# Waits that stand alone: a counter that nobody reads, raised behind 33 waits of a graph-network kernel

## The chip, the cores and the metric

The kernel runs on one core of a Trainium2 chip. The core has five engines with an instruction queue each: TensorE (PE in the profile; its weight loads stand as PEld), VectorE (DVE), ScalarE (ACT), GpSimd (POOL) and SyncE (SP), which here only issues DMAs. The engines synchronize by semaphores. The metric is the device time of one execution in microseconds (us), the median of the runs. A median of 3 runs of the kernel before is 5971.02 us.

## The reference

The input is a graph with 6250 nodes of 128 features and 106250 directed edges, sorted by destination. Four layers follow each other, each in the form "normalise, relu, layer, add to x":

```python
h = jnp.maximum(_layernorm(x, axis=-1), 0.0)
x = x + _L0_gnn_ref(h, ...)   # attention over the edges, 8 heads, typed weights
h = jnp.maximum(_layernorm(x, axis=-1), 0.0)
x = x + _L1_gnn_ref(h, src, dst)                 # degree-normalised sum of neighbours
h = jnp.maximum(_layernorm(x, axis=-1), 0.0)
x = x + _L2_gnn_ref(h, edge_index, edge_attr_128, ...)   # sigmoid gates by edge
h = jnp.maximum(_layernorm(x, axis=-1), 0.0)
x = x + _L3_gnn_ref(h, edge_index, ...)          # mean of neighbours, two matmuls, norm, gelu
```

What costs time in each is `x[src]`, a gather of one row for each edge, and `segment_sum(..., dst)`, a sum of the edges of each node.

## The kernel before

Edges are handled in tiles of 128 and in quads of 4 tiles. For each tile GpSimd issues one indirect DMA that gathers 128 rows from a table in DRAM by the source indices. VectorE makes a one-hot matrix (`S`) of destinations within a block of 128 nodes, TensorE multiplies it with the rows (line 1042, into `PSA`), and VectorE adds the product to the line of the block in an accumulator held on the chip (line 1583, `ACCR`; its address comes from a register). Everything is unrolled: there are no loops on the chip.

There are four stages with gathers, in this order: *scores and messages* (layer 0, the gathers of `pool_gathers(pool, 0, ...)`), *degree* (layer 1), *gated* (layer 2) and *mean* (layer 3, line 877). The gathered rows lie in a ring `G` of 4 quads (scores, gated) or 8 quads (degree, mean). GpSimd waits at the first gather of a quad until the quad that used this part of the ring was consumed (`rows_read`, line 805; in the scores stage also `mv_stored`, line 808).

Beside the stream of quads runs the stream of *turns*: when the last edges of a block of nodes are through, a short chain of steps finishes that block on all engines (statistics, normalisation, a matmul, a store), 57 turns in a stage, a turn every two or four quads. On VectorE a turn's steps hang on each other through one semaphore: `TurnChain` counts each step and waits for the count before the next. A block's number is only known on the chip, so each step first loads it into a register (`turn_block`, `whole_block`: the rows TENSOR_LOAD and, for the address sum, FUSED_REGOPS).

The places that the change touches are `pool_gathers` and the loop of line 877 on GpSimd; `sp_mixed`, `sp_edge_rows`, `sp_results` and `sp_layer0` on SyncE, which issue the row loads, the store of `G` to `mvd` (line 951), the load of `mvd` (line 946) and the stores of turns; the turn steps of ScalarE (lines 1294 to 1310, 1417, 1450); and the turn steps of VectorE (lines 1535 to 1550, 1633, 2156, 2157, 2187, 2206).

Of the kernel before, what the change touches and what calls it, by code (L numbers as in the profile page):

```python
# [86 lines left out]
def build(nc, sz, a):  # L87
# [4 lines left out]
    with ctx:  # L92
# [595 lines left out]
        def sp_proj(sp, n):  # L688
            s = proj[n]

            def step(b, r):
# [5 lines left out]
                if isinstance(b, int) and b == PLAN_LOADED:  # L697
# [23 lines left out]
                                              "rows_normed", "gelu_out", "rows_final")}  # L721
        MIX_STEPS = 4
# [96 lines left out]
        def _(pool):  # L819
# [14 lines left out]
            pool.wait_ge(planned, WINDOWS_KNOWN)  # L834
            for c in range(NC):
# [35 lines left out]
            for q in range(WLIVE):  # L871
                slot = q % DEEP
                if q >= DEEP:
                    pool.wait_ge(ps[4]["agg_done"], q - DEEP + 1)
                for j in range(QUAD):
# [21 lines left out]
        def sp_edge_rows(sp):  # L897

            def step(i, u):
                q, slot, turn, v = at(i, u, 0)  # L900
                if live(q):
                    wait(sp, gated["pre_done"], q - RING + 1)
                    wait(sp, gated["far_known"], q - 1)
                    sp.dma_start(RELROW[:, v % 2, :], reld.rearrange("(q r) e -> q (r e)", r=QUAD)[bass.ds(q, 1), :]
# [3 lines left out]
                if q == LIVE + 6:  # L908
                    sp.wait_ge(ps[3]["agg_done"], LIVE)
                    sp.dma_start(BROWW, wholed).then_inc(rows_in, 16)  # L910
# [8 lines left out]
        def sp_results(sp):  # L919

            def store(t):
                sp.wait_ge(sage["rows_final"], t + 1)
                wait(sp, out_stored, t * 16)
                b = whole_block(sp, t, 1)
# [4 lines left out]
        def sp_layer0(sp):  # L929
# [3 lines left out]
            def row(q, slot):  # L933
                wait(sp, scored["st_made"], q - RING + 1)
                sp.dma_start(RELROW0[:, slot, :], relt.rearrange("(q r) e -> q (r e)", r=QUAD)[bass.ds(q, 1), :]
                             .to_broadcast([P, QUAD * P])).then_inc(row_loaded[slot], 16)

            def step(i, u, scores, messages):
# [4 lines left out]
                if messages and valid(q):  # L943
                    sp.wait_ge(mv_stored[slot], (turn + 1) * 16)
                    wait(sp, weighted["weighted"], q - RING + 1)
                    sp.dma_start(MV[:, slot, :, :].rearrange("p j d -> p (j d)"),
                                 mvd[bass.ds(q, 1), :, :].rearrange("o p f -> (o p) f")).then_inc(mv_loaded[slot], 16)
                q, slot, turn, _ = at(i, u, 0)
                if scores and valid(q):
                    sp.wait_ge(s["gathered"][slot], gathered_by(q, slot, turn))  # L950
                    sp.dma_start(mvd[bass.ds(q, 1), :, :].rearrange("o p (j d) -> (o p) j d", j=QUAD),
                                 G2[:, slot, :, D:2 * D]).then_inc(mv_stored[slot], 16)
            def step_and_store(i, u, scores, messages):

                step(i, u, scores, messages)
                if i * UNROLL + u == LATE_FROM + WHOLE_STORED_AT:
                    sp.wait_ge(planned, LAID_OUT)
                    with nc.allow_non_contiguous_dma(reason="single words"):
# [299 lines left out]
        def _(act):  # L1258
# [26 lines left out]
            def act_degree(act):  # L1285
# [3 lines left out]
                def step(i, u, hist):  # L1289
                    now = early_turn(i, u, 5, hist)  # L1290
                    if now:
                        t, r = now
                        act.wait_ge(t_["multiplied"], t + 1)
                        if not isinstance(t, int) or t >= 2:
                            act.wait_ge(mixed_out, (t - 1) * 16)
                        nc.scalar.copy(line_of(QT, turn_block(act, t)), PB[2 + r][:, 2 * D:3 * D])
# [8 lines left out]
                    if now:  # L1305
                        t, r = now
                        act.wait_ge(t_["factors"], t * 2 + 2)
                        if not isinstance(t, int) or t >= 2:
                            act.wait_ge(t_["multiplied"], t - 1)
                        nc.scalar.activation(HN[:, r, :], line_of(X, turn_block(act, t)), ACT.Relu, bias=TS[:, r, 9:10],  # L1310
# [90 lines left out]
            def step(i, u):  # L1401
# [13 lines left out]
                if now:  # L1415
                    t, r = now
                    act.wait_ge(settled["dve_step"], t * GATE_STEPS + GATE_FACTORS)
                    wait(act, rows_stored, t * 16)
                    b = turn_block(act, t)
# [9 lines left out]
            def step(i, u):  # L1429
# [19 lines left out]
                if now:  # L1449
                    t, r = now  # L1450
                    wait(act, s["sage_turned"], t - 1)
# [856 lines left out]
```

## Time and profile before

| | us |
|---|---|
| median of 3 runs | 5971.02 |
| the 3 runs | 5965.17, 5971.02, 5978.27 |
| the profiled execution, its own time | 5978.27 |
| its span, first to last instruction | 5976.5 |
| PE busy | 3147.5 (53%) |
| DVE busy | 3115.5 (52%) |
| ACT busy | 1482.0 (25%) |
| POOL busy | 3389.3 (57%) |

No engine is busy for even two thirds of the span, so shares of busy time tell little here; what is to be read is which wait ends last in each stage. In the rows below, "idle before" an instruction is put down to the engine that released it; "remote" is a release that the profile could not put down to an instruction, and "issue" is time in which the engine waited for nothing that the profile shows. Instructions that only wait or only set registers are not counted as busy; they have a `q` behind the engine's name.

### The profile page before, as it was taken

The page shows a single profiled execution, that of the slowest core. Times are in us where ns is not written, and L with a number is a line of the kernel's source. Part 1 is how long each engine was busy: PE and PEld are TensorE (multiplying, and loading weights), DVE is VectorE, ACT ScalarE, POOL GpSimd, SP SyncE. Part 2 cuts the span into 40 slices and gives each one's busy share as a digit, 9 for nine tenths or more (in the row PEclk, how much of TensorE's full clock was granted, in tenths as well). Part 3 has the DMA queues.
Part 4 walks back from the last instruction along what each step waited for, and adds up shares of the span by engine and source line. Part 5 has one row for each costly group of instructions (what it writes and reads, how often), then busy time and mean ns, then how long its engine had stood idle before and what let it go on. Part 6 is the DMA issues. An engine that isn't in the chain of part 4 may idle for free. (4 is left out here: it accounts for less than half of the span.)

```text
span 5976.5 us, 65859 instructions
## 1 busy us (share of the span) xinstructions
PE 3147.5 (53%) x15785; PEld 2580.1 (43%) x15785; DVE 3115.5 (52%) x8346; ACT 1482.0 (25%) x2846; POOL 3389.3 (57%) x3531
## 2 busy tenths in 40 slices
PE   6434444434454444444445777777778535443433
PEld 4333434334344333333333666666666434433332
DVE  6556655555587555544444555555555435433334
ACT  2222222222212000001112444444444311111112
POOL 2555655656521666666663555555555466666664
PEclk8666766667766555556667888889888755555556
DMA  3555665666641111112224555555555411111111
GB/s 88 143 159 162 171 177 164 173 170 171 176 114 39 45 46 47 46 51 57 58 57 81 139 140 139 139 141 142 140 138 144 83 48 49 50 50 49 50 49 39
DMA packets 533638, 615.94 MB, mean 103 GB/s; under 512 B 95885, under 2 KB 418126, under 8 KB 533264
## 3 DMA queue, kind: packets, MB, share of 16 engines
q0 software_dynamic: 141168, 347.22, 22.1%
q1 hardware_dynamic: 392096, 264.52, 16.8%
q8 instruction: 140, 2.29, 0.2%
q14 instruction: 234, 1.92, 0.1%
HBM read 527.32 MB, written 84.05 MB: 102 GB/s over the span
## 5 line engine op out<-in xcount | busy, mean ns | idle before, releaser
L813 POOL DMA_INDIRECT G<-tab,SRC x2640 | 2550.6, 966 | 1896.9 <-issue 756.6
L1583 DVE TENSOR_TENSOR ACCR<-ACCR,PSA 128x128 f32 (+2 forms) x3488 | 1112.8, 319 | 1333.0 <-remote 843.7
L1042 PE MATMUL PSA<-G,S 128*128 128x128 f32 x3326 | 762.1, 394 | 598.1 <-issue 394.8
L877 POOL DMA_INDIRECT G<-tab,MV x783 | 739.9, 945 | 379.2 <-issue 224.0
L1042 PEld LDWEIGHTS PSA<-G,S 128*128 128x128 f32 x3326 | 660.7, 291 | 670.0 <-issue 656.0
L1042 PE MATMUL PSA<-FLG,S 128*128 128x256 f32 x1760 | 527.0, 452 | 271.8 <-DVE FLG L2172 263.8
L1042 PEld LDWEIGHTS PSA<-FLG,S 128*128 128x128 f32 x1760 | 383.1, 224 | 482.1 <-DVE FLG L2172 362.4
L1183 PE MATMUL PB<-QTR,ST 128*128 x1792 | 341.8, 351 | 353.3 <-issue 148.4
L1183 PEld LDWEIGHTS PB<-QTR,ST 128*128 128x128 f32 x1792 | 301.1, 254 | 387.9 <-issue 386.7
L1566 DVE TENSOR_TENSOR S<-PB,REL 128x512 f32<-128x512 f32 x664 | 454.8, 685 | 5.8
L2172 DVE TENSOR_TENSOR FLG<-G,PB 128x512 f32<-128x512 f32 x220 | 150.3, 683 | 466.0 <-ACT PB L1408 416.3
L1042 PE MATMUL PSA<-SCR,S 128*128 128x137 f32 x1792 | 319.5, 333 | 17.5 <-DVE ACCR L1583 17.5
L1237 PEld LDWEIGHTS PB<-W,SCR 128*128 128x128 f32 x1760 | 275.1, 221 | 73.5 <-issue 40.4
L1042 PEld LDWEIGHTS PSA<-SCR,S 128*128 128x128 f32 x1792 | 295.8, 240 | 22.0 <-DVE SCR L2077 21.9
L1237 PE MATMUL PB<-W,SCR 128*128 128x128 f32 x1760 | 276.5, 303 | 47.4 <-issue 33.1
L1406 ACT ACTIVATE FLG<-PB 128x512 f32<-128x512 f32 x220 | 129.9, 590 | 646.4 <-remote 312.6
L1241 PE MATMUL PB<-QTR,ST 128*128 x1760 | 248.5, 287 | 7.1 <-issue 7.0
L1245 PE MATMUL PB<-G,ident 128*128 128x512 f32 x440 | 240.1, 620 | 11.0 <-issue 10.1
L1115 PE MATMUL PB<-SCR 128*128 128x50 bf16 x880 | 73.1, 216 | 318.0 <-issue 200.7
L1241 PEld LDWEIGHTS PB<-QTR,ST 128*128 128x128 f32 x1760 | 231.4, 205 | 9.0 <-issue 9.0
L1361 ACT COPY SCR<-SCR 128x32 f32<-128x32 f32 x224 | 49.0, 219 | 690.6 <-remote 487.5
L1103 PE MATMUL PB<-W,SCR 128*128 128x512 f32 x114 | 92.9, 910 | 220.9 <-ACT SCR L1303 202.7
(416 smaller groups left out, 4346.0 us busy)
## 6 DMA issues: line engine op xcount, KB each, us to landing
mvd<-G SPq DMA_DIRECT2D x224, 256.0 KB
MV<-mvd SPq DMA_DIRECT2D x224, 256.0 KB
SCR<-in_ea_t SPq DMA_DIRECT2D x880, 64.0 KB
G<-tab,SRC POOLq DMA_INDIRECT x2640
S<-relt SPq DMA_DIRECT2D x224, 128.0 KB
SCR<-reld SPq DMA_DIRECT2D x220, 128.0 KB
G<-tab,MV POOLq DMA_INDIRECT x783
tab<-SCR SPq DMA_DIRECT2D x57, 128.0 KB
```

The costliest lines, as they stand in the source:

```text
L813: nc.gpsimd.indirect_dma_start(out=rows[:, slot, j, :], out_offset=None, in_=table, in_offset=bass.IndirectOffsetOnAxis(ap=SRC[:, k:k + 1] ...
L877: nc.gpsimd.indirect_dma_start(out=whole_rows(q, j), out_offset=None, in_=tab1, in_offset=bass.IndirectOffsetOnAxis(ap=SRCALL[:, k:k + 1], ...
L1042: last = nc.tensor.matmul((PSA if banks is None else banks)[:, par, j, 0:width], S[:, slot, j, :], rhs(j), start=True, stop=True)
L1103: nc.tensor.matmul(PB[2 + r][:, :], HNT[:, r, :], W[:, 0:4 * D], start=True, stop=False, skip_group_check=True)
L1183: last = nc.tensor.matmul(QD[v % 2][:, j, :], ST[:, v % 2, j, :], QT[:, bass.ds(blocks[j], 1), :].rearrange("p o d -> p (o d)"), start=Tru ...
L1237: nc.tensor.matmul(QD[v % 2][:, j, :], EA[:, slot, j, :], W[:, 4 * D:5 * D], start=j == 0, stop=False, skip_group_check=True)
L1241: nc.tensor.matmul(QD[v % 2][:, j, :], ST[:, v % 2, j, :], QT[:, bass.ds(blocks[j], 1), :].rearrange("p o d -> p (o d)"), start=False, sto ...
L1245: nc.tensor.matmul(QD[v % 2], ident[:, :], G2[:, slot, :, 0:D], start=False, stop=True, skip_group_check=True).then_inc(s["pre_done"], 1)
L1406: nc.scalar.activation(RHS[:, v % 2, :, D:2 * D], QD[v % 2], ACT.Sigmoid).then_inc(s["gate_done"], 1)
L1566: return v_.tensor_tensor(S[:, slot, :, :], bc(IOTAP, [P, QUAD, P], 1), rel[:, bass.ds(q * QUAD, QUAD)].unsqueeze(2).to_broadcast([P, QUAD ...
L1583: v_.tensor_tensor(rows, rows, banks[:, par, j, 0:width], ALU.add).then_inc(s["rows_added"], 1)
L2172: v_.tensor_tensor(RHS[:, v % 2, :, 0:D], G2[:, slot, :, D:2 * D], GATEP, ALU.mult).then_inc(s["multiplied"], 1)
```

## The change

A new semaphore `may_go` is raised by one, by the engine's own queue, at 33 places of the code, behind waits. No instruction waits for `may_go`. Some lines of the diff, one or two for each kind of place (the others have the same form):

```diff
+        may_go = sem("may_go")
...
                 if turn:
                     pool.wait_ge(rows_read[n], q - ring + 1)
                     if n == 0:
                         pool.wait_ge(mv_stored[slot], turn * 16)
+                    pool.sem_inc(may_go, 1)
...
             def store(t, r):
                 sp.wait_ge(mixed["staged"], t + 1)
+                sp.sem_inc(may_go, 1)
                 wait(sp, mixed_out, t * 16)
+                sp.sem_inc(may_go, 1)
                 b = turn_block(sp, t)
...
                     sp.wait_ge(s["gathered"][slot], gathered_by(q, slot, turn))
+                    sp.sem_inc(may_go, 1)
                     sp.dma_start(mvd[bass.ds(q, 1), :, :].rearrange("o p (j d) -> (o p) j d", j=QUAD),
...
                     dve.wait_ge(t_["staged"], t + 1)
+                    dve.sem_inc(may_go, 1)
                     dve.wait_ge(t_["rows_normed"], min(t + 3, TURNS_ALL) if isinstance(t, int) else t + 3)
+                    dve.sem_inc(may_go, 1)
                     wait(dve, t_["settled"], t)
+                    dve.sem_inc(may_go, 1)
...
             def turn_stats(c_, s, row, r):
                 c_(v_.bn_stats(TS[:, r, 0:6], row))
+                dve.sem_inc(may_go, 1)
                 c_(v_.bn_aggr(TS[:, r, 6:8], TS[:, r, 0:6]))
...
                 c_(v_.scalar_tensor_tensor(x_row, both[:, 0:D], OUTDEG[:, bass.ds(b, 1)], x_row, ALU.mult, ALU.add))
+                dve.sem_inc(may_go, 1)
                 c_(v_.tensor_scalar(both, both, 0.0, None, ALU.mult))
+                dve.sem_inc(may_go, 1)
                 turn_stats(c_, mixed, x_row, r)
```

| engine | before | after | added | where |
|---|---|---|---|---|
| GpSimd | 3760 | 4389 | 629 | one ahead of each quad of degree (212), gated (216), mean (200), one ahead of the window loads; none in scores |
| SyncE | 4068 | 5082 | 1014 | scores and messages 672, gated 219, turns and results 113, others |
| ScalarE | 4841 | 5009 | 168 | turns of degree 114, of mean 54 |
| VectorE | 16221 | 16899 | 678 | turns of degree (some 7 each), of gated (4 each), of mean (1 each) |
| TensorE | 12988 | 12988 | 0 | |

In the scores stage GpSimd already had two waits ahead of a quad, one on an EVENT_SEMAPHORE (line 808) and one on the gather; now both stand on one EVENT_SEMAPHORE, and the number of instructions stays.

No engine's other instructions change their order. What differs is where the waits stand. VectorE in a turn of the degree stage (staged, rows_normed, settled, rows_added and dve_step are semaphores), before:

```order
L766 TENSOR_LOAD FLG [waits settled_degree,rows_normed_degree,staged_degree]
L1539 ISA
L1539 TENSOR_TENSOR X<-X,PB3 128x128
L766 TENSOR_LOAD FLG [waits settled_degree,rows_normed_degree,rows_added_degree]
L2156 ISA x2
L2156 SCALAR_TENSOR_TENSOR X<-ACCR,OUTDEG,X 128x128
L2157 TENSOR_SCALAR ACCR<-ACCR 128x256 [waits dve_step_degree]
L1633 BN_STATS MASK<-X 128x6 [waits dve_step_degree]
L1634 BN_AGGR MASK<-MASK 128x2 [waits dve_step_degree]
```

and the same place of the changed kernel:

```order
L767 TENSOR_LOAD FLG [waits staged_degree,rows_normed_degree,settled_degree]
L1564 ISA
L1564 TENSOR_TENSOR X<-X,PB3 128x128
L767 TENSOR_LOAD FLG [waits rows_added_degree,rows_normed_degree,settled_degree]
L2185 ISA x2
L2185 SCALAR_TENSOR_TENSOR X<-ACCR,OUTDEG,X 128x128
L2187 TENSOR_SCALAR ACCR<-ACCR 128x256 [waits dve_step_degree]
L1661 BN_STATS MASK<-X 128x6 [waits dve_step_degree]
L1663 BN_AGGR MASK<-MASK 128x2 [waits dve_step_degree]
```

Nothing moved but the order of the waits: the three ahead of a TENSOR_LOAD are now met one after another in the order of the code, each by an EVENT_SEMAPHORE, and the waits of the last three rows, which rode on them, stand on EVENT_SEMAPHOREs ahead of them.

## Rows read from the trace of the kernel before

**Rows 1.** The span and the granted clock.
```profile
core 0: 5976.5 us, clock 0.695
```

**Rows 2.** Busy time by stage: scores, transition, degree (two halves), gated, mean.
```profile
core 0: us, PE busy (x) PEld busy (x) DVE busy (x) ACT busy (x) POOL busy (x), PEclk, DMA share, GB/s
240.00:1640.00 1400.00, 591.92 (x3406) 533.80 (x3405) 807.23 (x1912) 337.54 (x762) 816.70 (x814) 0.68 0.62 170
1940.00:2540.00 600.00, 274.64 (x1620) 222.98 (x1620) 328.65 (x914) 0.00 (x0) 394.31 (x417) 0.51 0.18 46
2540.00:3180.00 640.00, 287.38 (x1283) 219.87 (x1284) 280.36 (x926) 75.53 (x246) 418.24 (x444) 0.65 0.25 56
3240.00:4650.00 1410.00, 1105.73 (x5425) 876.34 (x5426) 750.80 (x1710) 656.32 (x1042) 797.51 (x841) 0.88 0.52 140
4690.00:5935.00 1245.00, 522.18 (x2255) 442.95 (x2254) 515.71 (x1671) 225.75 (x376) 795.64 (x842) 0.58 0.20 49
```

**Rows 3.** What GpSimd waited for (us, times, longest), 1940 to 3180: degree.
```profile
POOL G L813 <- issue: 243.2, 791, 1.9
POOL G L813 <- remote: 162.5, 58, 7.2
POOL G L813 <- PE PSA L1042: 18.4, 11, 3.3
```

**Rows 4.** The same, 4690 to 5935: mean.
```profile
POOL G L877 <- remote: 119.8, 42, 4.3
POOL G L877 <- PE PSA L1042: 35.4, 11, 3.9
```

**Rows 5.** GpSimd's instructions in time, 2206 to 2216: start, us, what, idle before.
```profile
2207.57 0.94 POOL L813 DMA_INDIRECT G<-tab,SRC  x1 [0.30 <-issue]
2208.82 0.94 POOL L813 DMA_INDIRECT G<-tab,SRC  x1 [0.30 <-issue]
2212.99 0.94 POOL L813 DMA_INDIRECT G<-tab,SRC  x1 [3.23 <-remote]
```

**Rows 6.** The same in the scores stage, 928 to 950.
```profile
929.01 1.36 POOL L813 DMA_INDIRECT G<-tab,SRC  x1 [1.93 <-DVE SCR L2070]
930.67 0.95 POOL L813 DMA_INDIRECT G<-tab,SRC  x1 [0.30 <-issue]
...
933.17 0.95 POOL L813 DMA_INDIRECT G<-tab,SRC  x1 [0.30 <-issue]
934.42 0.94 POOL L813 DMA_INDIRECT G<-tab,SRC  x1 [0.30 <-issue]
```

**Rows 7.** GpSimd's wait instructions of line 808 (duration ns, starts): all, and two alone.
```profile
L808 POOLq EVENT_SEMAPHORE  x216: 17/17/17, 189.3 to 1673.7; - x108
...
L808 POOLq EVENT_SEMAPHORE  x1: 17/17/17, 928.8 to 928.8; - x1
...
L808 POOLq EVENT_SEMAPHORE  x1: 17/17/17, 932.0 to 932.0; - x1
```

**Rows 8.** Gathers of scores, then of degree: busy us, mean ns, idle before.
```profile
L813 POOL DMA_INDIRECT G<-tab,SRC x814 | 816.7, 1003 | 581.7 <-DVE SCR L2070 351.9 <-issue 229.5 <-DMA mvd<-G 0.3
...
L813 POOL DMA_INDIRECT G<-tab,SRC x860 | 812.6, 945 | 424.0 <-issue 243.2 <-remote 162.5 <-PE PSA L1042 18.4
```

**Rows 9.** What the engines waited for, 3240 to 4650: gated.
```profile
POOL G L813 <- DVE FLG L2172: 363.5, 100, 6.8
...
DVE FLG L2172 <- ACT PB L1408: 390.6, 92, 24.1
...
PE PSA L1042 <- DVE FLG L2172: 244.7, 89, 9.0
```

**Rows 10.** VectorE's instructions in time, a turn of the gated stage, 3990 to 4004.
```profile
3994.00 0.29 DVE L2197 TENSOR_TENSOR ACCR<-ACCR  x1 [0.25 <-DVE ACCR L1583]
3994.43 0.29 DVE L2198 TENSOR_TENSOR X<-X,ACCR  x1
3994.76 0.69 DVE L1566 TENSOR_TENSOR S<-PB,REL 128x512 f32<-128x512 f32 x1
3999.10 0.69 DVE L2172 TENSOR_TENSOR FLG<-G,PB 128x512 f32<-128x512 f32 x1 [3.65 <-ACT PB L1408]
...
4002.45 0.29 DVE L1633 BATCH_NORM_STATS2 MASK<-X 128x6 f32 x1
4002.77 0.18 DVE L1634 BATCH_NORM_AGGREGATE MASK<-MASK 128x2 f32<-128x6 f32 x1
```

**Rows 11.** What GpSimd waited for, 240 to 1640: scores.
```profile
POOL G L813 <- DVE SCR L2070: 351.9, 62, 23.6
```

**Rows 12.** What SyncE's queue waited for, 240 to 1640.
```profile
SPq L951 <- DMA G<-tab,SRC: 396.1, 86, 8.0
SPq L935 <- ACT ST L1371: 119.6, 32, 22.1
SPq L84 <- DVE SCR L2077: 24.1, 33, 3.2
```

More of the change, by code:

```diff
@@ L834, in _ @@
             pool.wait_ge(planned, WINDOWS_KNOWN)
+            pool.sem_inc(may_go, 1)
             for c in range(NC):
@@ L874, in _ @@
                     pool.wait_ge(ps[4]["agg_done"], q - DEEP + 1)
+                    pool.sem_inc(may_go, 1)
                 for j in range(QUAD):
@@ L902, in step @@
                     wait(sp, gated["pre_done"], q - RING + 1)
+                    sp.sem_inc(may_go, 1)
                     wait(sp, gated["far_known"], q - 1)
+                    sp.sem_inc(may_go, 1)
                     sp.dma_start(RELROW[:, v % 2, :], reld.rearrange("(q r) e -> q (r e)", r=QUAD)[bass.ds(q, 1), :]
@@ L909, in step @@
                     sp.wait_ge(ps[3]["agg_done"], LIVE)
+                    sp.sem_inc(may_go, 1)
                     sp.dma_start(BROWW, wholed).then_inc(rows_in, 16)
@@ L922, in store @@
                 sp.wait_ge(sage["rows_final"], t + 1)
+                sp.sem_inc(may_go, 1)
                 wait(sp, out_stored, t * 16)
+                sp.sem_inc(may_go, 1)
                 b = whole_block(sp, t, 1)
@@ L934, in row @@
                 wait(sp, scored["st_made"], q - RING + 1)
+                sp.sem_inc(may_go, 1)
                 sp.dma_start(RELROW0[:, slot, :], relt.rearrange("(q r) e -> q (r e)", r=QUAD)[bass.ds(q, 1), :]
@@ L944, in step @@
                     sp.wait_ge(mv_stored[slot], (turn + 1) * 16)
+                    sp.sem_inc(may_go, 1)
                     wait(sp, weighted["weighted"], q - RING + 1)
+                    sp.sem_inc(may_go, 1)
                     sp.dma_start(MV[:, slot, :, :].rearrange("p j d -> p (j d)"),
@@ L950, in step @@
                     sp.wait_ge(s["gathered"][slot], gathered_by(q, slot, turn))
+                    sp.sem_inc(may_go, 1)
                     sp.dma_start(mvd[bass.ds(q, 1), :, :].rearrange("o p (j d) -> (o p) j d", j=QUAD),
@@ L957, in step_and_store @@
                     sp.wait_ge(planned, LAID_OUT)
+                    sp.sem_inc(may_go, 1)
                     with nc.allow_non_contiguous_dma(reason="single words"):
@@ L1293, in step @@
                         act.wait_ge(t_["multiplied"], t + 1)
+                        act.sem_inc(may_go, 1)
                         if not isinstance(t, int) or t >= 2:
                             act.wait_ge(mixed_out, (t - 1) * 16)
+                            act.sem_inc(may_go, 1)
                         nc.scalar.copy(line_of(QT, turn_block(act, t)), PB[2 + r][:, 2 * D:3 * D])
@@ L1307, in step @@
                         act.wait_ge(t_["factors"], t * 2 + 2)
+                        act.sem_inc(may_go, 1)
                         if not isinstance(t, int) or t >= 2:
                             act.wait_ge(t_["multiplied"], t - 1)
+                            act.sem_inc(may_go, 1)
                         nc.scalar.activation(HN[:, r, :], line_of(X, turn_block(act, t)), ACT.Relu, bias=TS[:, r, 9:10],
@@ L1418, in step @@
                     wait(act, rows_stored, t * 16)
+                    act.sem_inc(may_go, 1)
                     b = turn_block(act, t)
@@ L1451, in step @@
                     wait(act, s["sage_turned"], t - 1)
+                    act.sem_inc(may_go, 1)
                     nc.scalar.copy(MEANS[:, r, 1, :], line_of(H, whole_block(act, t))).then_inc(s["own_put"], 1)
@@ L1633, in turn_stats @@
                 c_(v_.bn_stats(TS[:, r, 0:6], row))
+                dve.sem_inc(may_go, 1)
                 c_(v_.bn_aggr(TS[:, r, 6:8], TS[:, r, 0:6]))
@@ L2156, in mix_stats @@
                 c_(v_.scalar_tensor_tensor(x_row, both[:, 0:D], OUTDEG[:, bass.ds(b, 1)], x_row, ALU.mult, ALU.add))
+                dve.sem_inc(may_go, 1)
                 c_(v_.tensor_scalar(both, both, 0.0, None, ALU.mult))
+                dve.sem_inc(may_go, 1)
                 turn_stats(c_, mixed, x_row, r)
@@ L2180, in step @@
                     turn_factors(chain(t, GATE_SPREAD), s_, t, r)
+                    dve.sem_inc(may_go, 1)
                 now = turn_at(i, u, 0)
@@ L2187, in step @@
                     c_(v_.tensor_scalar(both[:, D:2 * D], both[:, D:2 * D], 1e-6, None, ALU.max))
+                    dve.sem_inc(may_go, 1)
                     c_(v_.reciprocal(both[:, D:2 * D], both[:, D:2 * D]))
@@ L2206, in step @@
                     c_(v_.tensor_scalar(used, used, 0.0, None, ALU.mult))
+                    dve.sem_inc(may_go, 1)
                     turn_stats(c_, s_, line_of(X, b), r)
```

## The prediction

> **What bounds the kernel now.** I read the span and clock first [rows 1], then the busy time by stage [rows 2], then what GpSimd waits for in each stage [rows 3, 4, 9, 11], and then single instructions in time. The stages have different bounds. In degree GpSimd issues 417 gathers in 600 us and 444 in 640 us, 1.44 us each in both halves; in mean 842 in 1245 us, 1.48 us each [rows 2]. The first half of degree has no turns and the second has all of them (ACT goes from 0 to 75.53 us busy), and the price of a gather stays. So degree's pace hangs on the stream of gathers and not on how much the other engines have to do beside it. In time it is 0.94 us for a gather and 0.30 us to the next, 1.25 us from start to start, and now and then a stall, here of 3.23 us [rows 5]. The 69 stalls of degree sum to 180.9 us [rows 3], the 53 of mean to 155.2 us [rows 4]: the ring is full and GpSimd waits for TensorE to hand a quad back. Divided by the gathers, that is 180.9 / 860 = 0.21 us and 155.2 / 842 = 0.18 us: nearly the same, with a quarter fewer stalls. The stalls look like the filling up to a fixed pace and not like a price by the stall.
>
> In gated, TensorE is busy 1105.73 of 1410 us [rows 2] and waits 244.7 us for VectorE's multiply of line 2172; that multiply waits 390.6 us for ScalarE's sigmoid, and GpSimd 363.5 us for the multiply [rows 9]. It is a ring of TensorE, ScalarE and VectorE, and GpSimd has slack. In scores GpSimd is idle 351.9 us in 62 stalls [rows 11]. They are put down to VectorE (line 2070), but rows 7 show the wait instruction of line 808, for the store of `G` to `mvd`, starting at 928.8, right before the gather of 929.01: there the store was what ended the stall.
>
> **The change part by part.** It takes no work away. It adds 2489 instructions that only wait and count, none on TensorE.
>
> *GpSimd, a wait met in time.* 628 quads get an EVENT_SEMAPHORE. The scores stage had one ahead of each quad all along, 17 ns long [rows 7]. 929.01 is the start of a quad and 934.42 that of the next; the wait instruction between them started at 932.0, beside the gather before it [rows 7], and the idle time ahead of 934.42 is 0.30 us, as ahead of 933.17 in mid-quad [rows 6]. Bounds: 0 from this very engine and pair of instructions, 0.10 us from the VectorE rows below. I take 0.
>
> *GpSimd, a wait met late.* Here the rows show a price. The gather behind the late wait instruction starts 0.2 us after it and takes 1.36 us [rows 6, 7]; the gather of degree that carried its late wait itself takes 0.94 us [rows 5]. The means bear this out: 1003 ns against 945 ns, 58 ns x 814 = 47 us more in scores, which 62 x 0.42 = 26 us of stalls fill for more than half [rows 8, 11]. So each stall of degree and mean would end 0.42 us later: (69 + 53) x 0.42 = 51 us of GpSimd's time. Is it on the path? If the stalls fill up to a fixed pace, as 0.21 and 0.18 us by the gather say, the next stall gets shorter by the 0.42 us and nothing is lost; if each stall ends at a fixed time after GpSimd stops, all of it is. Ends 0 and 51 us. The rows of pace are nearer to the first; I take 5 us. Behind the waiting instruction only gathers are queued, and TensorE waits for them. The same in gated, 100 stalls [rows 9], 42 us, is on an engine with slack: 0. In scores the stalls already end in a wait instruction: 0.
>
> *SyncE.* 1014 instructions. Row and edge loads are asked for a quad or more ahead: 0. The store of `G` waits for the gathers, 396.1 us in 86 waits [rows 12], and GpSimd waits for the store in scores, so 0.02 (the 17 ns of a wait instruction) to 0.10 us for each of the 62 stalls are on that path: 1 to 6 us; I take 4 us. In its queue the loads of `MV` and of the row stand behind it. If every quad of scores felt it, 224 x 0.10 = 22 us.
>
> *ScalarE.* 168, all ahead of register loads of turns; degree's pace doesn't hang on turns: 0. Upper end 168 x 0.10 = 17 us.
>
> *VectorE.* 678. The step from line 2197 to 2198 has its wait in the queue (the address sum) and takes 3994.43 - (3994.00 + 0.29) = 0.14 us; the step from line 1633 to 1634 has it on the instruction and takes 4002.77 - (4002.45 + 0.29) = 0.03 us [rows 10]. So a wait that moves off costs some 0.10 us. Half of the 678 (3 a turn in degree, 2 in gated, 1 in mean: 339) part two steps like this, 34 us; the others stand ahead of a register load, which had to wait in the queue before as well, 0.02 to 0.10 us, 6 to 34 us. In degree and mean this lies beside the gathers (VectorE is busy 609 of 1240 us and 516 of 1245 us [rows 2]). In gated the steps of a turn come ahead of the multiply of line 2172, and VectorE sits idle right before it, 3.65 us at 3999.10 and 390.6 us in all [rows 9, 10]; four added waits, 0.4 us a turn, go into that. I take 0; without the cover 57 x 0.4 = 23 us.
>
> The Trainium skill has a rule that speaks against the change, in "Perfetto Trace Analysis", section "Per-instruction lifecycle: what the profiler-reported window actually captures": an instruction for an engine is pushed with its waits into a wait queue and the sequencer is free for the next, while an instruction that the sequencer executes itself keeps it until its waits are met. By that rule a late wait keeps the gather from being made ready, which is what 1.36 against 0.94 us shows, and the trace agrees; that a wait met in time costs nothing is shown by the 0.30 us. What it would make of the time if nothing absorbed it is the first rival.
>
> The sum: 5978.27 us of the profiled execution + 5 + 4 = 5987 us. That execution is the slowest of the three, 7.25 us above the median, so against the median 5971.02 + 9 = 5980 us.
>
> **The rivals.** *The late waits are paid in full (slower).* Place: the 122 stalls of degree and mean, 51 us, and 4 us in scores: 6026 us. It decides from where a stall doesn't shrink when the gathers before it came later. For it: the measured 0.42 us; stalls of one stage are alike. Against: that fewer stalls in mean add up to nearly the same idle time by the gather.
>
> *The gated ring takes up VectorE's added waits (slower).* 23 + 9 us: 6003 us. For it: TensorE waits 244.7 us for VectorE there, 89 times [rows 9]. Against: VectorE's own idle time lies between the turn's steps and the multiply.
>
> *Both waits of a quad on one instruction give scores something back (faster).* There the wait for line 2070 rode on the gather and that for the store stood ahead; now one instruction meets both. If the 1.36 us came from the two being met apart, it would fall to 0.95 us: 62 x 0.41 = 25 us, 5946 us. For it: only scores has two waits and only there 1.36 us stands. Against: the store's wait is the late one at 928.8, and it stays ahead of the gather.
>
> *Nothing can be seen.* All of it is absorbed: 5971 us.
>
> **How the numbers follow.** A difference of 0.2%, 12 us, is about what can be told from no change. The forecast gets 0.47, with its own range of 5962 to 5998 us, of which 0.34 is no difference, 0.11 slower and 0.02 faster; paid in full or for the greater part 0.24, slower; the gated ring 0.07, slower; something given back 0.10, faster; nothing 0.12, same. That is faster 0.12, same 0.46, slower 0.42. The range: 5952 us leaves out half of the faster rival, and 6034 us takes in the first slower one with some of the upper ends of ScalarE and SyncE.
>
> **What would show it.** For GpSimd: in degree and mean the gather behind a stall takes 1.36 us instead of 0.94 us, the idle time at other quads' starts stays 0.30 us, and the pace stays 1.44 us a gather with stalls that sum to less. If the pace goes to 1.50 us and the stalls stay as long, the first rival is at work. For VectorE: line 1634 starts 0.14 us after line 1633 ends instead of 0.03 us, and the waits before line 2172 shrink. The gather behind a stall in scores tells of the faster rival. The prediction is wrong if gated moves by more than 1%, or if a stage moves while its rows of waits don't.

## The result: 1.7% slower, and the profile after

| | us |
|---|---|
| kernel before, 4 runs on the chip of the comparison | 5968.1 (5952.2 to 5978.27) |
| changed kernel, 4 runs | 6066.15 (6057.18 to 6073.34) |
| ratio, 95% interval | 1.0168 [1.0148, 1.0187] |

That is 98 us more than before and 32 us above the upper end of the predicted range. The whole change was timed twice more, each time in a set with its own runs of the kernel before on the same chip: 1.0163 [1.0147, 1.0179] in a set where the kernel before takes 5961 us, and 1.0232 [1.0215, 1.0250] in one where it takes 6049 us.

The span and clock of the changed kernel, the answer to [rows 1]:

```profile
core 0: 6161.0 us, clock 0.690
```

This profiled execution is 95 us longer than the median of its timed runs. I therefore don't hold its stage lengths against those of before; stretches of some us, and counts, can be compared.

What GpSimd and the others waited for, changed kernel: degree (1995 to 3270), then gated (3340 to 4850). The columns are engine, tile and line, what released it, us in total, times, longest:

```profile
POOL G L815 <- issue: 243.9, 793, 1.7
POOL G L815 <- remote: 150.7, 44, 8.1
POOL G L815 <- PE PSA L1058: 58.0, 24, 4.2
...
DVE FLG L2203 <- ACT PB L1428: 438.9, 97, 24.0
POOL G L815 <- DVE FLG L2203: 416.9, 106, 6.4
...
PE PSA L1058 <- DVE FLG L2203: 274.4, 85, 7.8
```

In degree GpSimd's stalls on the two releasers other than "issue" are as many as in [rows 3], 68 and 69, but sum to 208.7 us and not 180.9: they are longer, by 0.4 us each. In gated GpSimd's wait for VectorE and VectorE's for ScalarE are both some 50 us longer than in [rows 9], 416.9 and 438.9 us against 363.5 and 390.6, over a stretch that is 7% longer.

Busy time by stage, the answer to [rows 2] (same columns; the two halves of degree, then gated):

```profile
1995.00:2595.00 600.00, 263.30 (x1587) 220.80 (x1587) 319.98 (x889) 0.00 (x0) 387.38 (x409) 0.50 0.17 45
2595.00:3270.00 675.00, 306.37 (x1324) 237.38 (x1323) 288.65 (x952) 75.46 (x246) 427.96 (x452) 0.64 0.24 54
3340.00:4850.00 1510.00, 1148.70 (x5578) 909.10 (x5578) 776.53 (x1765) 674.98 (x1072) 815.43 (x862) 0.87 0.52 134
```

Degree's pace is 600 / 409 = 1.47 and 675 / 452 = 1.49 us a gather, where it was 1.44. Not all of this is the change: a kernel below that leaves degree as it was takes 1335 us from the first gather of degree to the first of gated, where the kernel before takes 1317 us in its trace. The granted clock in the same stretches is 0.50, 0.64 and 0.87 against 0.51, 0.65 and 0.88 of the full level. A matmul of gated takes 1148.70 / 5578 = 0.206 us against 1105.73 / 5425 = 0.204, some 12 us of TensorE's busy time over the stage, so the clock holds at most a small part of the loss there. In time, GpSimd in degree, changed kernel; the answer to [rows 5]:

```profile
2199.04 0.95 POOL L815 DMA_INDIRECT G<-tab,SRC  x1 [3.81 <-remote]
...
2217.80 0.94 POOL L815 DMA_INDIRECT G<-tab,SRC  x1 [0.30 <-issue]
2222.56 0.94 POOL L815 DMA_INDIRECT G<-tab,SRC  x1 [3.82 <-remote]
```

and the stall of the kernel before that follows the one at 2212.99 of [rows 5]:

```profile
2235.87 0.94 POOL L813 DMA_INDIRECT G<-tab,SRC  x1 [3.20 <-remote]
```

From stall to stall, 16 gathers, it was 2235.87 - 2212.99 = 22.88 us and is 2222.56 - 2199.04 = 23.52 us. All of the 0.6 us lies in the stall at the end of the stretch, 3.82 for 3.20 us. The gather behind it still takes 0.94 us; the 1.36 us that I forecast for it is nowhere.

**The 0.27 us that became 0.81 us.** The gated stage shows why, since there the releaser is an instruction with a measured end: VectorE's multiply into `FLG`. Kernel before (start, us, what, idle before); the multiply is that of [rows 10] at 3999.10, and behind it comes:

```profile
4000.06 0.94 POOL L813 DMA_INDIRECT G<-tab,SRC  x1 [3.27 <-DVE FLG L2172]
```

Changed kernel, the same pair, and GpSimd's wait instruction between them (duration in ns, start):

```profile
3742.26 0.69 DVE L2203 TENSOR_TENSOR FLG<-G,PB 128x512 f32<-128x512 f32 x1 [6.28 <-ACT PB L1428]
3743.75 0.95 POOL L815 DMA_INDIRECT G<-tab,SRC  x1 [4.43 <-DVE FLG L2203]
...
L810 POOLq EVENT_SEMAPHORE  x1: 17/17/17, 3743.0 to 3743.0; - x1
```

Before, the gather starts 4000.06 - (3999.10 + 0.69) = 0.27 us after the multiply ends. Now the wait instruction is through at 3743.0, 0.05 us after the multiply's end, and the gather follows at 3743.75, 0.80 us after it. I took this lag for the stalls on VectorE of over 1.2 us in the stage, at the first gather of a quad: the median, the lowest and the highest tenth are all 0.27 us before (98 of them), and all 0.81 us in the second run of the whole change (94). It is the same at nearly every stall, 0.54 us more for each late wait. At a quad whose wait is met in time the gap is 0.30 us as before.

The Trainium skill describes the two ways in "Perfetto Trace Analysis", section "Per-instruction lifecycle: what the profiler-reported window actually captures": an engine's instruction waits in the wait queue, already decoded, while a sequencer-only instruction is waited on by the sequencer itself, which takes the next one only afterwards. The trace agrees in so far as the gather starts 0.54 us later when the wait ahead of it is such an instruction; that these 0.54 us are its decoding and hand-over is an inference, no row shows them apart. The prediction saw the same rule in the 1.36 us of [rows 6], and there the trace did not bear it out: that gather carried its late wait itself.

**A second thing comes with it.** Where the late waits of a stage all stand on instructions of their own, GpSimd also sits idle for 1.0 to 2.4 us behind the first gather of some quads, as here in the kernel below that has the increments in gated alone:

```profile
3636.85 0.95 POOL L816 DMA_INDIRECT G<-tab,SRC  x1 [4.08 <-DVE FLG L2175]
3639.86 0.95 POOL L816 DMA_INDIRECT G<-tab,SRC  x1 [2.06 <-issue]
```

In gated there are nine such idle times, most of them one every 26 quads, and 15 to 20 in the whole change. The kernel before has none, nor has any kernel whose late waits all ride on what they release. What makes them is not known. The nine of gated sum to some 17 us, 14 more than the usual gaps; how much of it reaches the time was not measured.

### The profile page after: what moved, and what is told of

It reads as the page before. It is cut to its first block and busy times, and to the rows that moved or that the text cites. A ratio compares the mean times of both kernels' runs of the same rounds, so it can differ in the third digit from the quotient of the medians.

```text
span 6161.0 us, 68348 instructions
## 1 busy us (share of the span) xinstructions
PE 3191.4 (52%) x15785; PEld 2633.2 (43%) x15785; DVE 3117.9 (51%) x8346; ACT 1481.9 (24%) x2846; POOL 3362.6 (55%) x3531
## 5 line engine op out<-in xcount | busy, mean ns | idle before, releaser
L815 POOL DMA_INDIRECT G<-tab,SRC x2640 | 2522.5, 956 | 2081.6 <-issue 788.3
L1058 PE MATMUL PSA<-G,S 128*128 128x128 f32 x3326 | 781.3, 400 | 849.9 <-issue 667.9
L1058 PEld LDWEIGHTS PSA<-G,S 128*128 128x128 f32 x3326 | 681.5, 298 | 928.4 <-issue 918.6
L1058 PE MATMUL PSA<-FLG,S 128*128 128x256 f32 x1760 | 543.1, 463 | 294.7 <-DVE FLG L2203 284.3
L1199 PE MATMUL PB<-QTR,ST 128*128 x1792 | 354.8, 361 | 597.7 <-DVE SCR L2099 409.6
L1058 PEld LDWEIGHTS PSA<-FLG,S 128*128 128x128 f32 x1760 | 395.7, 232 | 513.0 <-DVE FLG L2203 379.8
L1257 PE MATMUL PB<-QTR,ST 128*128 x1760 | 251.1, 284 | 44.0 <-issue 43.8
L2099 DVE TENSOR_TENSOR SCR<-G,PB 128x512 f32<-128x512 f32 x224 | 152.6, 681 | 70.8 <-remote 55.2
```

The costliest lines, as they stand in the source:

```text
L815: nc.gpsimd.indirect_dma_start(out=rows[:, slot, j, :], out_offset=None, in_=table, in_offset=bass.IndirectOffsetOnAxis(ap=SRC[:, k:k + 1] ...
L1058: last = nc.tensor.matmul((PSA if banks is None else banks)[:, par, j, 0:width], S[:, slot, j, :], rhs(j), start=True, stop=True)
L1199: last = nc.tensor.matmul(QD[v % 2][:, j, :], ST[:, v % 2, j, :], QT[:, bass.ds(blocks[j], 1), :].rearrange("p o d -> p (o d)"), start=Tru ...
L1257: nc.tensor.matmul(QD[v % 2][:, j, :], ST[:, v % 2, j, :], QT[:, bass.ds(blocks[j], 1), :].rearrange("p o d -> p (o d)"), start=False, sto ...
L2099: v_.tensor_tensor(PROD[:, v % 2, :, :], G2[:, slot, :, 0:D], QD[v % 2], ALU.mult).then_inc(s["multiplied"], 1)
```

## The experiments

Each kernel was timed in five rounds against the kernel before on the same chip. A difference in us is that of the two medians.

**One engine at a time.** Each kernel holds the increments of one engine only.

> Only the increments on GpSimd are kept (4 of 33 places, 629 added instructions), all others are taken out. Theory A (late waits of GpSimd are paid in full: the stall of degree takes 23.45 instead of 22.88 us by 16 gathers in the profile after): degree and mean together +50 us, and scores and gated their part too, so +60 to +90 us of the +98 us. Theory B (each added instruction that waits and counts costs by its number, whatever engine it is on): 629 of 2489, +25 us. Theory C (the waits of SyncE in scores and gated): +0 to +10 us.

> Only the increments on SyncE are kept (13 places, 1014 added instructions). Theory A: +0 to +10 us. Theory B: 1014 of 2489, +40 us. Theory C: +50 us or more, nearly all of it in scores and gated.

> Only the increments on VectorE are kept (13 places, 678 added instructions). Theory A: 0 us, beside the gathers. Theory B: 678 of 2489, +27 us. The rival of the prediction on the gated ring: +23 us, all in gated.

> Only the increments on ScalarE are kept (6 or 7 places, 168 added instructions). Theory A: 0 us. Theory B: 168 of 2489, +7 us. If the four kernels of this call sum to the +98 us of the whole change, the engines' parts simply add.

| only | added | ratio | 95% interval |
|---|---|---|---|
| GpSimd | 629 | 1.0203 | [1.0180, 1.0225] |
| SyncE | 1014 | 0.9995 | [0.9983, 1.0008] |
| VectorE | 678 | 1.0023 | [1.0012, 1.0034] |
| ScalarE | 168 | 1.0005 | [0.9994, 1.0016] |

GpSimd's quarter of the instructions makes nearly all of it: 121 us, where 60 to 90 were expected. The largest part, SyncE's, costs nothing that can be told from noise.

**Is it the instruction or the place of the wait?** In the first of these two kernels the increment stands ahead of the wait, in degree, gated and mean:

```diff
                 if turn:
+                    if n:
+                        pool.sem_inc(may_go, 1)
                     pool.wait_ge(rows_read[n], q - ring + 1)
```

In the second nothing is counted, but a wait that was met at the start of the program comes first. The first wait rides on the gather, and so the late one goes onto an instruction of its own:

```diff
                 if turn:
+                    if n:
+                        pool.wait_ge(consts, 1)
                     pool.wait_ge(rows_read[n], q - ring + 1)
```

> The kernel before, with the increments of GpSimd in degree, gated and mean (628 of them), but put ahead of each wait: the instruction is there, and the wait still rides on the gather. Theory A (what costs is that a wait that comes late stands on an instruction of its own, and the gather behind it is taken up later): 0 us. Theory B (each added instruction costs GpSimd by its number): as the kernel with GpSimd's increments alone has it in these three stages, some 85 us of its +2.0%.

> The kernel before, with the wait of each quad in degree, gated and mean on an EVENT_SEMAPHORE of its own as in the change, but without the increment (a wait that is long met rides on the gather instead). Theory A: nearly all of the cost of these stages, +60 to +85 us. Rival A2 (it is the increment on the waiting instruction that delays the gather: 0.77 us from that instruction to the gather in the changed kernel against 0.22 us in scores before): the gather starts 0.22 us behind its wait instruction and takes 1.36 us; next gather 0.13 us earlier than with the increment, so some 20 us less than the full cost if only the sum counts; 0 us if only the increment costs.

The 628 instructions ahead of the waits, which wait for nothing themselves: 1.0006 [0.9995, 1.0016]. The same number of waits without a single increment, but with the late one on its own instruction: 1.0135 [1.0120, 1.0151], 79 us. The lag in gated is 0.77 us here: the 0.04 us that are left to 0.81 are the increment's. So the number of instructions is not what is paid; where the late wait stands is. In gated GpSimd's stalls in the second kernel:

```profile
3740.85 0.95 POOL L815 DMA_INDIRECT G<-tab,SRC  x1 [4.02 <-DVE FLG L2175]
3754.99 0.95 POOL L815 DMA_INDIRECT G<-tab,SRC  x1 [4.42 <-DVE FLG L2175]
```

14.14 us lie between them, two quads. The median of such distances is 14.12 us in this kernel and 13.64 us in the one with the increments ahead of the waits, timed in the same set, where the kernel before takes 6032 us. (In the trace of the kernel before it is 13.48 us.)

**The scores stage.** The order of its two waits is turned round; no instruction is added or counted:

```diff
                 if turn:
-                    pool.wait_ge(rows_read[n], q - ring + 1)
                     if n == 0:
                         pool.wait_ge(mv_stored[slot], turn * 16)
+                    pool.wait_ge(rows_read[n], q - ring + 1)
```

> The kernel before, only the two waits of a quad in the scores stage change places: the late one (the store of G to mvd) rides on the gather and the one for VectorE stands alone ahead of it. No instruction is added or removed. Theory A: the 62 stalls of scores each get back some 0.4 us, -25 us or -0.4%. Rival (scores is bound by another loop): 0 us.

1.0061 [1.0047, 1.0074], 36 us slower where a gain of 25 us was expected. It is the wait for VectorE that comes last, not the store's, and it had ridden on the gather. The kernel before has the proof, which I had misread. VectorE's last step of the quad and the gather released by it:

```profile
928.06 0.68 DVE L2070 TENSOR_TENSOR SCR<-G,PB 128x512 f32<-128x512 f32 x1
```

It ends at 928.74, and the gather of [rows 6] starts at 929.01: 0.27 us, as in gated, and so it is at all 62 stalls of the stage. The wait instruction at 928.8 of [rows 7] went through because the queue moved on when the stalled gather was released; in the order of the program it belongs to the next quad, whose store had long been done. In the whole change:

```profile
953.91 0.68 DVE L2099 TENSOR_TENSOR SCR<-G,PB 128x512 f32<-128x512 f32 x1
955.42 0.95 POOL L815 DMA_INDIRECT G<-tab,SRC  x1 [7.38 <-DVE SCR L2099]
```

The gather starts 0.83 us after the step's end, 0.56 us later than before, and takes 0.95 us instead of 1.36. Its end comes 1.78 us after the step instead of 1.63, only 0.15 us later. In the kernel with the two waits turned round the lag is 0.77 us and the gather's end 0.09 us later than before.

**The gated stage alone, and what in it is paid.** The increment for n == 3 only:

> The kernel before, with the increment only ahead of the quads of the gated stage (216 added instructions). The prediction held that GpSimd has slack there: 0 us. Stage lengths of the first call say otherwise (gated grew by 51 us with GpSimd's increments alone): +45 to +55 us, all in gated. If it is 0 and the gated stage only grew because other stages came out of step, the cost is a matter of phase.

1.0084 [1.0070, 1.0098], 49 us, in a stage to which the prediction gave nothing because GpSimd "has slack". Three ways to spend GpSimd's time there were tried against it. First one memset of a column in mid-quad:

```diff
                     ).then_inc(s["gathered"][slot], 16)
+                    if n == 3 and j == 1:
+                        if q:
+                            pool.wait_ge(may_go, q)
+                        nc.gpsimd.memset(small[:, 4:5], 0.0).then_inc(may_go, 1)
```

> In the gated stage alone, a GpSimd memset of one column is put in the middle of each quad (after its second gather), 220 in all; no wait of the kernel before is moved, and its own wait is always met in time. It asks what GpSimd's own working time is worth in that stage. In the kernel before, most quads of the stage begin with a gather that stalls on VectorE's flags. Theory A (what is paid is the time between the flag and the start of the stalled gather; work in the middle of a quad eats into the stall instead): under 10 us, ratio 1.000 to 1.0015, and the stalls get shorter by the memset's time. Theory B (GpSimd's whole turn is the pace, stalls included): 220 memsets at 0.2 to 0.4 us with their gaps, 44 to 88 us, ratio 1.007 to 1.015.

1.0003 [0.9994, 1.0012], but this tells nothing. GpSimd in time shows why:

```profile
4001.57 0.95 POOL L814 DMA_INDIRECT G<-tab,SRC  x1 [0.30 <-issue]
4002.52 0.11 POOL L821 MEMSET small<- 128x1 f32 x1
4002.82 0.95 POOL L814 DMA_INDIRECT G<-tab,SRC  x1 [0.19 <-issue]
```

The two gathers are 1.25 us apart, as everywhere: the memset fits into the gap between them. So the next two kernels have six memsets a quad, in mid-quad and ahead of the first gather:

```diff
                 if turn:
                     pool.wait_ge(rows_read[n], q - ring + 1)
                     if n == 0:
                         pool.wait_ge(mv_stored[slot], turn * 16)
+                if n == 3:
+                    for m in range(6):
+                        if q and m == 0:
+                            pool.wait_ge(may_go, q * 6)
+                        nc.gpsimd.memset(small[:, 4 + m:5 + m], 0.0).then_inc(may_go, 1)
```

> In the gated stage, six GpSimd memsets of one column each after the second gather of every quad (220 quads, 1320 memsets of 0.12 us). The first of them lies in the 0.30 us gap between two gathers, as the run with one memset showed; the other five should lengthen the quad by 0.4 to 0.9 us, 90 to 200 us over the stage. Theory A (only the start of a gather after a stall is paid; work inside a quad shortens the next stall): under 15 us, ratio below 1.0025, since 363 us of stalls take it up. Theory B (GpSimd's own time is the pace of the stage): 90 us or more, ratio 1.015 or more.

> The same six memsets in each quad of the gated stage, now ahead of its first gather; the wait for VectorE's flags rides on the first of them, so that no late wait stands on an instruction of its own, but the first gather starts later after it is met, by five or six memsets (0.5 to 1.0 us). Theory A (the later start after a stall is what is paid, whatever makes it): 100 to 120 stalls times 0.5 to 1.0 us, 50 to 120 us, ratio 1.008 to 1.020, and well above the run with the memsets in mid-quad. Theory B (GpSimd's time anywhere is paid): the same as the run with the memsets in mid-quad. Theory C (only the wait's own instruction costs, not what it delays): under 15 us.

In mid-quad: 1.0005 [0.9996, 1.0014]. At the restart: 1.0040 [1.0028, 1.0052], 22 us. The six overlap each other and take 0.27 us together, so both doses are smaller than I had reckoned. In mid-quad:

```profile
4002.28 0.95 POOL L814 DMA_INDIRECT G<-tab,SRC  x1 [0.31 <-issue]
4003.22 0.26 POOL L822 MEMSET small<- 128x1 f32 x6
4003.63 0.95 POOL L814 DMA_INDIRECT G<-tab,SRC  x1 [0.15 <-issue]
```

4003.63 - 4002.28 = 1.35 us, 0.10 us a quad, 22 us over 220 quads; of these 3 us show in the time, with an interval of -2 to 8 us. At the restart:

```profile
4010.45 0.69 DVE L2178 TENSOR_TENSOR FLG<-G,PB 128x512 f32<-128x512 f32 x1 [3.97 <-ACT PB L1414]
...
4011.20 0.27 POOL L814 MEMSET small<- 128x1 f32 x6 [3.27 <-DVE FLG L2178]
4011.61 0.94 POOL L819 DMA_INDIRECT G<-tab,SRC  x1
```

the first gather starts 4011.61 - 4011.14 = 0.47 us after the multiply and not 0.27, 0.20 us later. 107 stalls of over 2 us by 0.20 us are 21 us; 22 us were measured, with an interval of 17 to 31. In neither kernel is GpSimd idle for over 1 us inside a quad. So in this stage a later start after the release is paid though no late wait stands alone, while most of GpSimd's time inside the quad is not.

The last one puts the increment in every second quad of the stage (`if n == 3 and q % 2`):

> The increment between GpSimd's wait and its first gather in every second quad of the gated stage (110 of 220, 108 of them after a wait). All 216 cost 0.84% [0.70, 0.98], about 50 us. Theory A (a fixed price for each late wait on its own instruction): half, 18 to 32 us, ratio 1.003 to 1.0055. Theory B (the next quad, whose wait still rides on its gather, gets the delay back): under 10 us, ratio below 1.0015.

1.0076 [1.0063, 1.0089], 42 us and not half of 49. Both theories missed. What GpSimd waited for in it:

```profile
POOL G L816 <- DVE FLG L2175: 432.9, 97, 6.7
```

and its stalls in time:

```profile
4009.40 0.95 POOL L816 DMA_INDIRECT G<-tab,SRC  x1 [4.45 <-DVE FLG L2175]
4023.48 0.95 POOL L816 DMA_INDIRECT G<-tab,SRC  x1 [4.37 <-DVE FLG L2175]
4037.53 0.95 POOL L816 DMA_INDIRECT G<-tab,SRC  x1 [4.32 <-DVE FLG L2175]
```

The stage has one stall for two quads, every 14.1 us, and here it falls on the quads that carry the wait instruction: of the 98 stalls of over 2 us, 80 have the lag of 0.81 us and 16 that of 0.27. 80 x 0.54 = 43 us, against 42 measured. Here the price goes by stalls at a wait instruction, not by wait instructions. Whether the stalls are drawn to these quads or fell there by chance isn't shown: in the kernel with the increments ahead of the waits 2 of 110 stalls are at the odd quads. The idle times of over 1 us behind a quad's first gather are absent in this kernel, so its 42 us have no part of them.

**VectorE in the gated stage only.**

> VectorE's added instructions only where the gated stage runs (228 of the 678). All of VectorE's cost 0.23% and by the lengths of the stages about 7 us of it were in the gated stage and 5 in the degree stage. Theory A (VectorE's late waits there lie in the ring in which GpSimd stalls on VectorE's flags): 5 to 9 us, ratio 1.0008 to 1.0015. Theory B (the cost of VectorE's part was somewhere else, or noise between blocks of runs): 1.0000 within 0.0008.

1.0000 [0.9992, 1.0009]: nothing. VectorE's 0.23% is not in the gated ring, at least not in this set; the 7 us that the stage lengths of the earlier single execution had put there don't show in these times.

**The whole and the sum of its parts.**

> The whole change once more, on the chip of the run beside it. GpSimd's part alone measured 1.0203 [1.0180, 1.0225] and the whole change 1.0168 [1.0148, 1.0187], but on different chips and in different sets of runs. Theory A (the parts act one after the other in the same ring: the whole costs GpSimd's part and VectorE's 0.2%, both somewhat overlapping): equal to the GpSimd part of the run beside it within 0.25%, on either side. Theory B (the waits of the other engines, which come later, hide part of GpSimd's): below it by 0.3% or more.

> GpSimd's part alone again (629 added instructions), on the same chip and with the same runs of the kernel before as the whole change. Theory A: 1.0165 to 1.0215, with the whole change within 0.25% of it. Theory B: above the whole change by 0.3% or more. By stages, both: scores +30 us or more (62 late waits), degree +16 (22 to 69), gated +46 to +51, mean +18 to +22.

Whole 1.0163 [1.0147, 1.0179], GpSimd's part 1.0147 [1.0132, 1.0162]. In us that is 92 and 90. The part is not dearer than the whole; the first two measurements, which had it the other way, came from sets in which the kernel before took 5968 and 6044 us. But the part alone, 1.0203 there, is now below the 1.0165 that was expected at the least. Then GpSimd's increments by stage, and the whole beside them:

> GpSimd's increment in the scores stage alone (216): no instruction more, since the store's wait already had one of its own, but VectorE's late wait now stands on it too instead of on the gather. Theory A (the later start of the gather is paid: 0.83 us after VectorE's last scores instruction instead of 0.27, in 64 to 78 stalls): 30 to 45 us, ratio 1.005 to 1.0075. Theory B (the later end is paid: 1.78 instead of 1.63 us): 10 to 12 us, ratio 1.0015 to 1.0025. Theory C (prediction's rival: something is given back): below 0.9995.

> GpSimd's increments in the degree and mean stages alone (212 and 200). Theory A (each late wait on its own instruction starts the gather 0.54 us later, and each is paid): 100 to 122 stalls by 0.54 us less what the ring absorbs, 30 to 45 us by the stages' lengths in the runs so far (degree 14 to 27, mean 17 to 24), ratio 1.005 to 1.0075. Theory B (the prediction's term of 5 us, most of it absorbed): 1.001 or less.

> The whole change beside the two parts. Theory A (the parts add up: scores, degree and mean from these runs, gated 50 us, VectorE up to 14): their sum within 20 us, some 110 to 130 us where scores cost 30 to 45, 90 to 105 us where they cost 10. Theory B (one stage's later start is taken back in the next): below the sum by over 25 us.

| part | ratio | us |
|---|---|---|
| GpSimd, scores | 1.0064 [1.0051, 1.0078] | 39 |
| GpSimd, degree and mean | 1.0056 [1.0042, 1.0069] | 35 |
| GpSimd, gated (run above, another set) | 1.0084 [1.0070, 1.0098] | 49 |
| VectorE (run above, another set) | 1.0023 [1.0012, 1.0034] | 12 |
| sum | | 135 |
| whole | 1.0232 [1.0215, 1.0250] | 140 |

The parts add up within their intervals, though two of the four are from other sets. The 39 us of scores are what 0.56 us by its 64 to 78 stalls gives, 36 to 44 us, and not the 10 to 12 us that the later end would give. What GpSimd waited for in scores (240 to 1690), with the increments in degree and mean only, and then with those in scores only:

```profile
POOL G L816 <- DVE SCR L2074: 381.3, 64, 25.1
```

```profile
POOL G L816 <- DVE SCR L2073: 423.2, 100, 21.9
```

The wait grew by 42 us, about as much as the time.

**What stays open.** In the set where the kernel before takes 5961 us the whole costs 92 us, in the one with 6049 us 140 us. By the distance from the first gather of a stage to that of the next, in single executions, the change adds 7 us in scores, 27 in degree, 35 in gated and 17 in mean on the first, and 36, 31, 50 and 22 on the second (against runs there that leave the stage as it was, for gated in the first set the one with VectorE's increments, which cost nothing). The start lag is 0.83 us in scores on either, but GpSimd's part alone, on the first, adds 19 us in scores where the whole adds 7, so single executions are far apart here. In gated some 95 stalls of the first by 0.54 us would be 51 us and 35 are paid, so that the full price of a stall, which the experiments in gated found where the kernel before takes 6032 us, is not a constant of the kernel. Why the scores stage loses so much less in one set was not found, nor why it loses 39 us in the other although the gather ends only 0.15 us later. How much the idle times behind a quad's first gather add is open too. No version came out faster than the kernel before; one that counts at GpSimd without the price is the one with the increment ahead of the wait.

## Why the prediction was wrong, step by step

- *A wait of GpSimd that is met in time, 0 us.* Right as far as shown: the gap at such quads is 0.30 us in the changed kernel, and 628 instructions that only count cost 1.0006. No run has waits that are met in time and no late ones.
- *A late wait, 0.42 us each.* Wrong in kind and size. I took the gather's 1.36 us in scores for the price of a wait instruction. It was a gather with a wait riding on it behind one; with all waits ahead it takes 0.95 us. The price is in the start: 0.81 against 0.27 us after the release, 0.54 us. The trace before had the 0.27 us in both stages (3999.79 to 4000.06, and 928.74 to 929.01), but no late wait on an instruction of GpSimd's own to compare it with.
- *Absorbed in degree and mean, 5 of 51 us.* Wrong, and a term of the sum: 35 us [25, 42]. The step was to read "fewer stalls, nearly the same idle time by the gather" as a fixed pace to which stalls fill up. Two averages that agree say nothing about what one stall does when it is released later. The 122 stalls of [rows 3, 4] by 0.54 us would be 66 us; so about half is paid. That is the first rival, in that the late waits are paid and a stall does not shrink; its 51 us were 122 stalls at 0.42 us, paid in full, where the 35 us are about half of 122 at 0.54.
- *Gated, 0 us, since GpSimd has slack.* Wrong, and the largest miss: 49 us. I wrote down a ring of TensorE, ScalarE and VectorE. GpSimd stalled 100 times on VectorE there, and the gather that it then issued feeds the quad for which the others wait later: the ring goes through GpSimd's restart. Its slack is real for work in mid-quad (most of 22 us were free) and absent at the restart (a dose of 21 us cost 22).
- *Scores, 0 us, because the stalls already ended in a wait instruction.* Wrong: 39 us. The instruction seen at 928.8 was not the one that the stall ended in. The faster rival fell with it: the two waits on one instruction did take the gather from 1.36 to 0.95 us, but it starts 0.56 us later.
- *SyncE, 4 us.* 0.9995, an interval of -10 to 5 us. The 4 us lie in it; they can't be told from nothing.
- *ScalarE, 0 us.* 1.0005, an interval of -4 to 10 us: right.
- *VectorE, 0 us.* 12 us, interval 7 to 21; the 0.10 us by step was right. A turn's step in the changed kernel: 3760.21 - (3759.78 + 0.29) = 0.14 us, as forecast for line 1634 of before:

```profile
3759.78 0.29 DVE L1661 BATCH_NORM_STATS2 MASK<-X 128x6 f32 x1 [0.24 <-issue]
3760.21 0.18 DVE L1663 BATCH_NORM_AGGREGATE MASK<-MASK 128x2 f32<-128x6 f32 x1
```

   The cover was not whole, though, and where it fails wasn't found; in the one set in which gated's part was timed alone it cost nothing.
- *The range.* Its upper end took in the first rival but no case in which gated or scores carried GpSimd's late waits as well, though the sum of these, with the same price a stall, was to be had from [rows 9, 11].

## What to carry to other kernels

Where an engine issues DMAs and is often stalled, the wait that comes last should ride on the DMA instruction; put counts, and waits that are met early, so that they don't push it off. Take the lag from the end of the releasing instruction to the start of the released one in the trace: it hardly varies from stall to stall, a change of where waits stand will move it, and the number of stalls times its growth is a first estimate of the cost: here 42 us were paid of 43 in gated with every second quad, 39 of some 40 in scores, 35 of 51 in gated in another set, and about half in degree and mean. An engine that is idle for a third of a stage has slack for work in the middle of its turn but none at the point where it is released, if what it issues there is what the others wait for next; shares of idle time and averages by the instruction don't tell the two apart.

## What the runs showed of the hardware

- A gather of GpSimd that carries its late wait starts 0.27 us after the releasing VectorE instruction ends, and 0.81 us if the wait stands on an EVENT_SEMAPHORE ahead of it that also counts, 0.77 us if on one that only waits. The lowest and the highest tenth agree with the median to 0.01 us.
- 628 EVENT_SEMAPHOREs that only count, ahead of the waits, cost GpSimd nothing that can be measured (1.0006 [0.9995, 1.0016]), and 1014 that wait and count cost SyncE nothing (0.9995 [0.9983, 1.0008]).
- The 1.36 us of a stalled gather was seen only where an EVENT_SEMAPHORE with a wait met in time preceded a gather with a late wait of its own; with one that only counts there it takes 0.94 us.
- Where all late waits of the stage stand on EVENT_SEMAPHOREs, GpSimd was idle for 1.0 to 2.4 us behind the first gather of a quad nine times in gated and three times in scores, in gated mostly every 26 quads; with all late waits on the gathers, never.
- Six GpSimd memsets of one column, 0.11 to 0.12 us each, take 0.27 us together, and one of them fits into the 0.30 us between two gathers.
- The kernel before took medians of 5961 to 6049 us from set to set, and the same change cost 1.6% in one and 2.3% in another.
